# Gated and two-layer cross-attention on eight cores: the first stage reordered on every queue

## The chip, the cores and the metric

The kernel runs as one program on the 8 cores of one Trainium2 chip; each core computes 128 of the 1,024 rows of the output, and the cores exchange nothing. A core has five engines with their own queues: PE (matrix products, with PEld for its weight loads), DVE, ACT, POOL and SP, which here only issues DMAs. The metric is the device time of the slowest core in microseconds.

## The reference

For each of 4 batches, `x` is 256 rows of 256, and `ctx` is 256 rows of 256. Everything is float32.

```
a   = layer_norm(ctx) * gamma + beta                    # gated stage: 16 heads of 16
x   = x + tanh(gate) * (softmax(x Wq.T (a Wk.T).T / 4) (a Wv.T)) Wo.T     # masked by mask
for layer in (1, 2):                                    # 16 heads of 128
    h  = layer_norm(x) * scale + offset
    q, k, v = h wq + bq,  ctx wk + bk,  ctx wv + bv
    k, v    = k with a row bias_k,  v with a row bias_v          # 257 keys
    x  = x + softmax(q k.T / sqrt(128)) v wo + bo
h = layer_norm(x) * scale + offset
out = x + gelu(h w_fc1 + b_fc1) w_fc2 + b_fc2
```

## The kernel before, in words

Heads are taken in pairs: 8 pairs in the gated stage, 8 in each layer. Keys and values of both layers depend on `ctx` alone, so their projections are spread as "fills" of PE time over the whole program: `(K, p)` is the keys of pair p, `(V, n, tt)` the values of quad n (two pairs) for half of the tokens. The tables `GATED_FILL`, `END_FILL` and `STEP_FILL` say which fill stands in which step. In the gated stage, step k of PE's loop does the transposes of pair k-2, the fill of step k, the scores of pair k, and every second step values and output of earlier pairs. In a layer, step p does scores of pair p, transposes of p-1, its fill, the queries of p+2, output of p-2 and values of p-1.

Projections with `wk`, `wv` and `wo` are done in three passes over a high and a low part. ACT copies a half of a weight quad to the high part (`splits_hi`, L717), POOL subtracts for the low part (`splits_lo`, L1081; the first half of the first value quad is DVE's, L975), and PE waits for the low part. The tables `ACT_HI` and `POOL_LO` say before which step; -11 is the gated stage's step 0, -1 its last round and 0 the first step of layer 1. For `wo` DVE makes the high part (L918) and POOL the low (L1089).

SP issues every DMA from one queue in a fixed order, first a written list (L354 to L370), then a list sorted by step: a weight quad is issued when the buffer that it needs has been split (`done_at`), the rows `beta` at the step in `BETA_AT`, a half of `wo` two steps ahead of its use. SP waits in order, so a load whose buffer isn't free holds all behind it. `beta` is the bias of the values, computed on POOL from `bv_s` (L1097), written to HBM as `beta_rows` (L365) and read back into all 128 partitions from its one row (L327).

In the first stage PE runs 10 warming products on zeros, transposes the context and `x`, then the normalised context; `q0`, the first half of the gated keys, all gated values, the scores of pair 0. DVE's maxima of pair 0 (L953) stand behind the mask and behind DVE's own weight split; ACT's first exponentials (L726) stand behind the split of the first value quad, which stands behind `kbH` (L784), which needs POOL's chain: `beta_s`, three operations on the mask, then `kb_d` and `kb_s`. Products of a projection go to one of three banks of PSUM in turn (`take_bank`), and a bank is free when its last reader, ACT or DVE, is done.

## Time and profile before

| | before |
|---|---|
| time, median of 2 runs | 154.16 us (153.62 to 154.7) |
| the profiled execution's own time | 154.96 us |
| its span, slowest core (core 3) | 153.2 us |
| spans of the eight cores | 147.6 to 153.2 us |
| PE / DVE / ACT / POOL busy | 93% / 68% / 67% / 48% |
| DMA moved per core | 23.58 MB, 154 GB/s over the span |

Busy shares are means over stages with different limits, so the rows further down are read by stage. A busy PE isn't a PE at its peak, since products overlap; the time from one product's start to the next one's is the better measure. The time lies 1.76 us above the span of the slowest core.

### The profile page before, as it was taken

What the parts mean: (1) busy time and instruction counts of PE and PEld (TensorE: products, weight loads), DVE (VectorE), ACT (ScalarE), POOL (GpSimd) and SP (SyncE); (2) the same over time, 40 slices, a digit from 0 to 9 for tenths busy, and PEclk for the clock granted to TensorE, in tenths of its full rate; (3) what the DMA queues carried; (4) which work ended last, traced back from release to release, by engine and by line L of the source; (5) the groups of instructions that cost most, each with busy time, mean ns of one, the idle gap of its engine ahead of it and who ended that gap; (6) DMA issues with size and microseconds to landing.
All of it is one profiled execution on the core that took longest, in us unless ns stands there. A gap on an engine that the chain in (4) does not pass through costs nothing.

```text
span 153.2 us, 3307 instructions; the slowest of 8 cores (147.6 to 153.2 us)
## 1 busy us (share of the span) xinstructions
PE 143.1 (93%) x1094; PEld 130.1 (85%) x1094; DVE 103.5 (68%) x325; ACT 102.2 (67%) x276; POOL 73.7 (48%) x81
## 2 busy tenths in 40 slices
PE   7994999999999999999499999999998999999992
PEld 7972778778689999999389999998997999979992
DVE  1653756787655698774398965648989997853471
ACT  3553947997777499699457746756888665636550
POOL 3066583688360078658296970004869965300000
PEclk9999689999999999999999999999999999999999
DMA  4998998679869198886966994007589212000000
GB/s 152 158 275 225 165 198 269 67 174 309 256 141 365 55 266 81 168 291 101 307 220 159 211 297 164 0 0 265 216 89 245 85 68 68 4 0 0 4 0 34
DMA packets 8689, 23.58 MB, mean 154 GB/s; under 512 B 1104, under 2 KB 1488, under 8 KB 8416
## 3 DMA queue, kind: packets, MB, share of 16 engines
q1 hardware_dynamic: 8672, 23.36, 58.6%
q8 instruction: 9, 0.15, 0.4%
q14 instruction: 8, 0.07, 0.1%
HBM read 23.21 MB, written 0.15 MB: 153 GB/s over the span
## 4 chain that ended last, share of the span: by engine, by line
PE 51%; DMA 14%; DVE 9%; ACT 9%; issue 7%; POOL 5%; SPq 2%; ACTq 0%; DVEq 0%
DMA wo_raw<-wo 11%; PE ring L267 7%; PE ring L268 7%; PE ring L269 7%; PE ring L431 5%; PE a_ps L593 5%; ACT pr L726 5%; PE pt_ps L502 4%; DMA bv_s<-bv_rows 3%; DVE pr L878 3%; PE ring L675 2%; PE sc L445 2%; PE o_ps L267 2%; PE o_ps L269 2%; PE o_ps L268 2%
## 5 line engine op out<-in xcount | busy, mean ns | idle before, releaser
L1089 POOL TENSOR_TENSOR woL<-wo_raw,woH 128x512 fp32r<-128x512 f32 x15 | 19.2, 1279 | 32.1 <-DVE woH L918 32.1
L1081 POOL TENSOR_TENSOR wkL<-wk_raw,wkH 128x512 fp32r<-128x512 f32 x16 | 20.6, 1306 | 7.4 <-ACT wkH L717 7.2
L1081 POOL TENSOR_TENSOR wvL<-wv_raw,wvH 128x512 fp32r<-128x512 f32 x15 | 19.5, 1311 | 9.5 <-ACT wvH L717 9.5
L878 DVE TENSOR_SCALAR_CACHE_REDUCE pr<-pr,rs 128x256 f32<-128x256 f32 x48 | 21.1, 477 | 0.8
L734 ACT ACTIVATE pt<-pt_ps 128x512 f32<-128x512 f32 x24 | 14.3, 595 | 7.6 <-PE pt_ps L502 7.4
L502 PE MATMUL pt_ps<-ident,pr 128*128 128x128 f32 x96 | 15.6, 286 | 3.8 <-DVE pr L878 3.4
L267 PE MATMUL ring<-ctxH,wkH 128*128 128x256 f32 x64 | 19.0, 298 | 0.0
L268 PE MATMUL ring<-ctxL,wkH 128*128 128x256 f32 x64 | 17.9, 279 | 0.0
L269 PE MATMUL ring<-ctxH,wkL 128*128 128x256 f32 x64 | 17.9, 279 | 0.0
L502 PEld LDWEIGHTS pt_ps<-ident,pr 128*128 128x128 f32 x96 | 10.9, 144 | 7.3 <-DVE pr L878 6.6
L726 ACT ACTIVATE pr<-sc,nb 128x257 f32<-128x257 f32 x32 | 14.9, 476 | 3.1 <-DVE nb L871 2.8
L431 PE MATMUL ring<-hT,wq_raw 128*128 128x128 f32 x128 | 16.9, 275 | 0.0
L894 DVE SCALAR_TENSOR_TENSOR kL<-ring,kH 128x512 fp32r<-128x512 f32 x16 | 11.0, 689 | 7.6 <-ACT kH L741 7.5
L593 PE MATMUL a_ps<-pt,v 128*128 128x128 f32 x120 | 16.0, 276 | 0.0
L761 ACT ACTIVATE aH<-a_ps,prm 128x128 fp32r<-128x128 f32 x30 | 9.4, 366 | 9.8 <-PE a_ps L593 9.8
L431 PEld LDWEIGHTS ring<-hT,wq_raw 128*128 128x128 f32 x128 | 15.7, 191 | 0.2
L593 PEld LDWEIGHTS a_ps<-pt,v 128*128 128x128 f32 x120 | 14.7, 191 | 0.3 <-issue 0.2
L267 PE MATMUL ring<-wvH,ctxH 128*128 128x512 f32 x32 | 14.3, 448 | 0.0
L918 DVE CAST woH<-wo_raw 128x512 fp32r<-128x512 f32 x15 | 9.9, 660 | 5.3 <-DMA wo_raw<-wo 5.2
L268 PE MATMUL ring<-wvL,ctxH 128*128 128x512 f32 x32 | 13.1, 410 | 0.0
L269 PE MATMUL ring<-wvH,ctxL 128*128 128x512 f32 x32 | 13.1, 410 | 0.0
L871 DVE TENSOR_REDUCE nb<-sc 128x2 f32<-128x514 f32 x16 | 11.0, 685 | 1.9 <-PE sc L269 1.8
(129 smaller groups left out, 376.3 us busy)
## 6 DMA issues: line engine op xcount, KB each, us to landing
wv_raw<-wv SPq DMA_DIRECT2D x8, 512.0 KB, 8.3
wk_raw<-wk SPq DMA_DIRECT2D x8, 512.0 KB, 7.9
wq_raw<-wq SPq DMA_DIRECT2D x8, 512.0 KB, 7.9
wo_raw<-wo SPq DMA_DIRECT2D x16, 256.0 KB, 5.6
beta<-beta_rows SPq DMA_DIRECT2D x8, 256.0 KB, 7.2
w_s<-w SPq DMA_DIRECT2D x2, 1024.0 KB, 8.6
w0o_s<-w0o SPq DMA_DIRECT2D x1, 512.0 KB, 7.9
rows_b<-out_rows SPq DMA_DIRECT2D x1, 384.0 KB, 9.7
```

The lines of the kernel that those rows point to most:

```text
L267: pe.matmul(dst, lhs[0], rhs[0], start=first, stop=False)
L268: pe.matmul(dst, lhs[0], rhs[1], start=False, stop=False)
L269: return pe.matmul(dst, lhs[1], rhs[0], start=False, stop=last)
L431: mm = pe.matmul(dst[:, h * P:(h + 1) * P], wq_raw[:, n % 2, c:c + HD], hT[:, kt, :], start=kt == 0, stop=kt == KT - 1)
L502: mm = pe.transpose(pt_ps[:, c:c + P], pr[:, s % 2, h, tt * P:(tt + 1) * P], ident[:, :])
L593: mm = pe.matmul(heads_bank(p, h), v[:, n % VSLOTS, tt, hh * HD:(hh + 1) * HD], pt[:, (G0 + p) % PT_SLOTS, (h * TT + tt) * P:(h * TT + tt ...
L726: e = act.activation(pr[:, s % 2, h, 0:width], src[:, h, 0:width], ACT.Exp, bias=nb[:, s % 2, h:h + 1], scale=scale, accum_out=sm[:, s % 2 ...
L734: act.activation(pt[:, s % PT_SLOTS, :], pt_ps[:, :], ACT.Copy).then_inc(pt_cp, 1)
L871: dve.tensor_reduce(nb[:, s % 2, :], sc[:, :, 0:TOK], AX_X, ALU.max, negate=True).then_inc(s_max, 1)
L878: t = dve.tensor_scalar(pr[:, s % 2, h, 0:SEQ], pr[:, s % 2, h, 0:SEQ], rs[:, s % 2, h:h + 1], None, ALU.mult, ALU.add, accum_out=told[:, ...
L1081: pool.tensor_tensor(half(flat(lo[:, n % WSLOTS]), h), half(raw[:, n % 2, :], h), as_f32(half(flat(hi[:, n % WSLOTS]), h)), ALU.subtract). ...
L1089: pool.tensor_tensor(half(flat(woL[:, n % 2]), h), half(wo_raw[:, :], h), as_f32(half(flat(woH[:, n % 2]), h)), ALU.subtract).then_inc(wo_ ...
```

## The change

The first stage is put in another order on every queue.

- SP: `x` and the parameters `prm` come before the gated query weights, the gated value weights directly behind the gated key weights, then the first key quad in two halves (one for each pair), the write of `beta_rows`, and only then value weights. Mask and bias rows are issued by ACT at its start. The gated output weights come ahead of the second `beta`.
- `beta_rows` is written in 8 copies, and partitions 16c to 16c+15 read copy c. The sum for it is laid out on 32 partitions instead of 8.
- Fills: the first two key projections go to steps 0 and 1 of the gated stage, ahead of the first values. Each later fill of the gated stage and the norm moves with it, so that layer 1's steps 0 to 4 hold three fills instead of four (step 4 holds none).
- Key weights are split by pair, so that a projection waits for its half alone. The high and the low split share one table. DVE makes no weight split any more. The keys have 5 slots instead of 4.
- PE: 5 warming products instead of 10, and 2 behind the transposes of `x`; gated values in two halves around the scores of pair 0.
- ACT: the affine step and `q0` ahead of the context's high part; first key split ahead of `kbH`, tanh behind it; exponentials of pair 0 ahead of the loop. POOL: two mask operations instead of three.
- The last norm's transposes are done in two halves, each with its own bank and wait, with 2 warming products instead of 4 behind them.

On SP at the program's start, the queue stood as follows; `wk` and `wv` are the key and value weights of quads 0 and 1 in this order, `w0q`, `w0k`, `w0v`, `w0o` the gated stage's weights.

```order
L354 DMA c_rows<-ctx_rows 128x512
L355 DMA w0q_s<-w0q 128x512
L356 DMA x<-x_rows 128x256
L357 DMA prm<-cols 128x155
L358 DMA w0k_s<-w0k 128x512
L359 DMA mask<-mask_rows 128x256
L360 DMA bv_s<-bv_rows 8x1024
L361 DMA w0v_s<-w0v 128x512
L313 DMA wv_raw<-wv 128x1024
L319 DMA wk_raw<-wk 128x1024
L365 DMA beta_rows<-beta_s 8x512
L313 DMA wv_raw<-wv 128x1024
```

Now it stands so, the two halves of a key quad in one row.

```order
L364 DMA c_rows<-ctx_rows 128x512
L365 DMA x<-x_rows 128x256
L366 DMA prm<-cols 128x155
L367 DMA w0q_s<-w0q 128x512
L368 DMA w0k_s<-w0k 128x512
L369 DMA w0v_s<-w0v 128x512
L328 DMA wk_raw<-wk 128x2x256 x2
L373 DMA beta_rows<-beta_s 32x8x128
L319 DMA wv_raw<-wv 128x1024
L337 DMA beta<-beta_rows 128x1x512
L328 DMA wk_raw<-wk 128x2x256 x2
```

The key weights of quad 0 moved ahead of the value weights, and the write of `beta_rows`, with SP's wait for POOL, moved ahead of all value weights; the second key quad now stands behind the first `beta`, whose issue waits until the write has landed.

On ACT, from the first gated key split on to the third exponentials; `pr` rows are exponentials, `kH` high parts of projected keys.

```order
L698 ACTIVATE k0H<-ring 128x256
L784 ACTIVATE kbH<-kb_s 128x32
L717 ACTIVATE wvH<-wv_raw 128x512 x2
L726 ACTIVATE pr,sm<-s,nb 128x256 x2
L698 ACTIVATE k0H<-ring 128x256
L717 ACTIVATE wkH<-wk_raw 128x512 x2
L726 ACTIVATE pr,sm<-s,nb 128x256 x2
L734 ACTIVATE pt<-pt_ps 128x512
L717 ACTIVATE wvH<-wv_raw 128x512
L726 ACTIVATE pr,sm<-s,nb 128x256 x2
```

The same place now:

```order
L712 ACTIVATE k0H<-ring 128x256
L805 ACTIVATE ctxH<-o_ps 128x512
L736 ACTIVATE wkH<-wk_raw 128x2x256 x2
L808 ACTIVATE kbH<-kb_s 128x32
L809 ACTIVATE prm<-prm 128x1
L746 ACTIVATE pr,sm<-s,nb 128x256 x2
L736 ACTIVATE wvH<-wv_raw 128x512 x2
L712 ACTIVATE k0H<-ring 128x256
L761 ACTIVATE kH<-ring 128x2x256
L736 ACTIVATE wkH<-wk_raw 128x2x256
L746 ACTIVATE pr,sm<-s,nb 128x256 x2
```

The split of the second key quad's first half (the last `wkH` row) now stands ahead of the second exponentials; before, that quad was split three pairs later.

On SP in layer 1, from the queries' third weight quad on: `wo` rows are the halves of output weights (quad 1 first and second half, then quad 2 first half), `wv` at the end is quad 6.

```order
L333 DMA wq_raw<-wq 128x1024
L319 DMA wk_raw<-wk 128x1024
L339 DMA wo_raw<-wo 128x512
L327 DMA beta<-beta_rows 128x512
L319 DMA wk_raw<-wk 128x1024
L339 DMA wo_raw<-wo 128x512
L333 DMA wq_raw<-wq 128x1024
L327 DMA beta<-beta_rows 128x512
L339 DMA wo_raw<-wo 128x512
L313 DMA wv_raw<-wv 128x1024
```

The same place now:

```order
L343 DMA wq_raw<-wq 128x1024
L325 DMA wk_raw<-wk 128x1024
L349 DMA wo_raw<-wo 128x512
L337 DMA beta<-beta_rows 128x1x512
L349 DMA wo_raw<-wo 128x512
L343 DMA wq_raw<-wq 128x1024
L349 DMA wo_raw<-wo 128x512
L319 DMA wv_raw<-wv 128x1024
```

A key quad and the sixth `beta` no longer stand between the first `wo` half of quad 1 and that of quad 2.

The core of the diff:

```diff
-WARM_UP = 10
+WARM_UP = 5
+KSLOTS = 5
-GATED_FILL = {1: [(V, 0, 0)], 2: [(V, 0, 1)], 3: [(K, 0)], 4: [(K, 1)], 5: [(V, 1, 0)], 6: [(V, 1, 1)], 7: [(K, 2)],
-              8: [(K, 3)], 9: [(V, 2, 0)]}
+GATED_FILL = {0: [(K, 0)], 1: [(K, 1)], 2: [(V, 0, 0)], 3: [(V, 0, 1)], 4: [(K, 2)], 5: [(K, 3)], 6: [(V, 1, 0)],
+              7: [(V, 1, 1)], 8: [(K, 4)], 9: [(K, 5)]}
...
-    0: [(K, 6)], 1: [(K, 7)], 2: [(K, 8)], 3: [], 4: [(K, 9)], 5: [(V, 4, 0)], 6: [(V, 4, 1)], 7: [(V, 5, 0)],
+    0: [(K, 8)], 1: [(K, 9)], 2: [(V, 3, 1)], 3: [], 4: [], 5: [(V, 4, 0)], 6: [(V, 4, 1)], 7: [(V, 5, 0)],
...
-BETA_AT = {2: -8, 3: -5, 4: 0, 5: 1, 6: 7, 7: 9}
+BETA_AT = {2: -7, 3: -4, 4: 0, 5: 3, 6: 7, 7: 9}
-ACT_HI = {-12: [(V, 0, 0), (V, 0, 1)], -10: [(K, 0, 0), (K, 0, 1)], -9: [(V, 1, 0)], -8: [(V, 1, 1)],
...
+SPLITS = {-12: [(K, 0, 0), (K, 0, 1)], -11: [(V, 0, 0), (V, 0, 1)], -10: [(K, 1, 0)], -9: [(K, 1, 1)],
+          -8: [(V, 1, 0)], -7: [(V, 1, 1)], -6: [(K, 2, 0), (K, 2, 1)], -5: [(V, 2, 0)], -4: [(V, 2, 1)],
+          -3: [(K, 3, 0), (K, 3, 1)], -2: [(V, 3, 0), (V, 3, 1)], -1: [(K, 4, 0), (K, 4, 1)],
...
             # SP
+            def load_wk_pair(n, h):
+                sp.dma_start(weight_half(K, quad_view(wk_raw[:, n, :]), h),
+                             weight_half(K, quad_view(wk[n]), h)).then_inc(d_wk_pair[n][h], 16)
...
-                src = beta_rows[n]
-                sp.dma_start(beta[:, n % 2, :], bass.AP(tensor=src.tensor, offset=src.offset,
-                                                        ap=[[0, P], [1, QW]])).then_inc(d_beta[n % 2], 16)
+                src = beta_rows[0, n]
+                sp.dma_start(beta[:, n % 2, :], bass.AP(tensor=src.tensor, offset=src.offset, ap=[
+                    [QUADS * QW, BCOPIES], [0, P // BCOPIES], [1, QW]])).then_inc(d_beta[n % 2], 16)
...
+            sp.wait_ge(beta_done, 1)
+            sp.dma_start(bass.AP(tensor=beta_rows.tensor, offset=beta_rows.offset, ap=[
+                [BW, BPARTS], [QUADS * QW, BCOPIES], [1, BW]]),
+                beta_s[:, :].unsqueeze(1).to_broadcast([BPARTS, BCOPIES, BW])).then_inc(d_rows_out, 16)
             load_wv(0)
-            load_wk(0)
-            sp.wait_ge(beta_done, 1)
-            sp.dma_start(beta_rows, beta_s[:, :]).then_inc(d_rows_out, 16)
+            load_beta(0)
+            load_wk_pair(1, 0)
+            load_wk_pair(1, 1)
             load_wv(1)
             sp.dma_start(flat(w0o_s[:, :, :]), w0o).then_inc(d_w0o, 16)
-            load_beta(0)
-            load_wk(1)
             load_beta(1)
             # PE
-                pe.wait_ge(wk_lo[n % WSLOTS], split_count(n, 2))
+                pe.wait_ge(wk_lo[n % WSLOTS], split_count(n, p % 2 + 1))
...
             gated_keys(0)
-            gated_rows()
+            gated_rows(0)
+            gated_scores(0)
+            gated_rows(1)
+            gated_keys(1)
+            pe.wait_ge(c_lo, 1)
...
             keep_warm(9)
-            norm_transposes(NORMS - 1)
-            keep_warm(4)
+            for kt in range(KT):
+                pe.wait_ge(ln_xn, TT + NORMS - 1 + kt)
+                pe.transpose((pt_ps, a_ps)[kt][:, 0:P], xn[:, kt * P:(kt + 1) * P], ident[:, :]).then_inc(ln_tr, 1)
+            keep_warm(2)
             # ACT, at its start
+            for i in range(2):
+                act.dma_start(bv_s[:, i, :], bass.AP(tensor=bv_rows.tensor, offset=bv_rows.offset + i * QW, ap=[
+                    [2 * QW, QUADS], [BW, QW // BW], [1, BW]])).then_inc(d_bv, 16)
+            act.dma_start(mask8[:, :], mask_rows).then_inc(d_mask, 16)
             # DVE
+            mask_queries(0)
+            gated_keys_lo(0)
+            mask_queries(1)
             dve.wait_ge(c_hi, 1)
...
-            mask_queries()
-            gated_keys_lo(0)
-
-            dve.wait_ge(wv_hi[0], 1)
-            dve.tensor_tensor(half(flat(wvL[:, 0]), 0), half(wv_raw[:, 0, :], 0), as_f32(half(flat(wvH[:, 0]), 0)),
-                              ALU.subtract).then_inc(wv_lo[0], 1)
             dve.wait_ge(mask_ready, 1)
```

## Rows read from the trace of the kernel before

**Rows 1.** Cores: span, and mean granted TensorE clock as a share of full speed.
```profile
core 1: 150.7 us, clock 0.977
...
core 3: 153.2 us, clock 0.989
...
core 5: 147.6 us, clock 0.998
```

**Rows 2.** Stretches of core 3: start:end, length, busy per engine, clock, DMA share, GB/s.
```profile
2.00:15.90 13.90, 11.39 (x64) 9.65 (x62) 6.74 (x19) 6.19 (x17) 5.96 (x9) 1.00 0.92 231
15.90:20.90 5.00, 5.00 (x18) 3.61 (x16) 3.14 (x16) 3.94 (x12) 3.22 (x3) 0.66 0.96 171
20.90:44.50 23.60, 23.44 (x211) 18.74 (x211) 16.74 (x64) 19.11 (x51) 14.58 (x20) 1.00 0.78 197
51.70:95.50 43.80, 41.23 (x328) 39.37 (x327) 32.09 (x96) 31.74 (x89) 27.88 (x29) 1.00 0.78 200
```

**Rows 3.** Timeline of core 3, first stage: start, length, engine, line, operation [idle before].
```profile
11.39 0.38 PE L517 MATMUL sc<-k0H,q0mH 32*128 32x256 f32 x2
...
13.14 0.23 ACT L784 ACTIVATE kbH<-kb_s 128x32 fp32r<-128x32 f32 x1 [2.99 <-POOL kb_s L1109]
13.28 1.13 ACT L717 ACTIVATE wvH<-wv_raw 128x512 fp32r<-128x512 f32 x2
...
14.54 0.42 DVE L953 CUSTOM_DVE_ANT_0 s<-sc,maskb 128x256 f32<-128x256 f32 x1
...
15.91 0.50 PE L267 MATMUL ring<-wvH,ctxH 128*128 128x512 f32 x1
...
20.92 0.39 PE L517 MATMUL sc<-k0H,q0mH 32*128 32x256 f32 x2
```

**Rows 4.** Timeline of SP's queue on core 3: two of its first DMAs.
```profile
4.05 0.35 SPq L361 DMA_DIRECT2D w0v_s<-w0v  x1
...
13.70 0.43 SPq L319 DMA_DIRECT2D wk_raw<-wk  x1
```

**Rows 5.** DMA issues of core 3: count, KB each, median us from issue to landing.
```profile
wo_raw<-wo SPq DMA_DIRECT2D x16, 256.0 KB, 5.6
beta<-beta_rows SPq DMA_DIRECT2D x8, 256.0 KB, 7.2
...
w0v_s<-w0v SPq DMA_DIRECT2D x1, 256.0 KB, 5.3
...
prm<-cols SPq DMA_DIRECT2D x1, 77.5 KB, 5.2
```

**Rows 6.** DMA issues between 13.6 and 14 us: the second key quad.
```profile
wk_raw<-wk SPq DMA_DIRECT2D x1, 512.0 KB, 9.1
```

**Rows 7.** Costliest groups of the page: busy and mean ns, idle before and its releaser.
```profile
L1081 POOL TENSOR_TENSOR wkL<-wk_raw,wkH 128x512 fp32r<-128x512 f32 x16 | 20.6, 1306 | 7.4 <-ACT wkH L717 7.2
...
L878 DVE TENSOR_SCALAR_CACHE_REDUCE pr<-pr,rs 128x256 f32<-128x256 f32 x48 | 21.1, 477 | 0.8
...
L894 DVE SCALAR_TENSOR_TENSOR kL<-ring,kH 128x512 fp32r<-128x512 f32 x16 | 11.0, 689 | 7.6 <-ACT kH L741 7.5
```

**Rows 8.** Timeline, PE of core 5: first scores of layer 1's steps 3 to 5.
```profile
62.64 0.36 PE L267 MATMUL sc<-kH,qH 128*128 128x258 f32 x1
...
66.29 0.36 PE L267 MATMUL sc<-kH,qH 128*128 128x258 f32 x1
...
71.36 0.37 PE L267 MATMUL sc<-kH,qH 128*128 128x258 f32 x1
```

**Rows 9.** Timeline of core 3: scores of layer 1's steps 5 and 6, DVE between.
```profile
73.50 0.37 PE L267 MATMUL sc<-kH,qH 128*128 128x258 f32 x1
...
75.23 0.43 DVE L918 CAST woH<-wo_raw 128x512 fp32r<-128x512 f32 x1 [4.48 <-DMA wo_raw<-wo]
...
81.02 0.37 PE L267 MATMUL sc<-kH,qH 128*128 128x258 f32 x1
```

**Rows 10.** Timeline of core 3 at the last norm.
```profile
143.18 0.73 DVE L1048 TENSOR_SCALAR hT<-pt_ps,prm 128x128 f32<-128x128 f32 x2 [0.53 <-PE pt_ps L398]
```

More of the change, by code:

```diff
@@ L223, in build_program @@
         d_bv, d_rows_out = sem("d_bv"), sem("d_rows_out")
+        d_wk_pair = [[sem(f"d_wk{n}_pair{h}") for h in range(2)] for n in range(2)]
         d_wo = [sem(f"d_wo{h}") for h in range(2)]
@@ L664, in _ @@
             keep_warm(9)
-            norm_transposes(NORMS - 1)
-            keep_warm(4)
+            for kt in range(KT):
+                pe.wait_ge(ln_xn, TT + NORMS - 1 + kt)
+                pe.transpose((pt_ps, a_ps)[kt][:, 0:P], xn[:, kt * P:(kt + 1) * P], ident[:, :]).then_inc(ln_tr, 1)
+            keep_warm(2)
             pe.wait_ge(d_w1, 16)
@@ L960, in _ @@
             dve.memset(eps[:, :], EPS).then_inc(consts, 1)
-            norm(0, [c_rows[:, t, :] for t in range(TT)], [c_n[:, t, :] for t in range(TT)], 0)
+            dve.wait_ge(d_crows, 16)
+            norm_stats([c_rows[:, t, :] for t in range(TT)], 0)
+            norm_root(0, TT)
+            norm_scale(0, [c_rows[:, t, :] for t in range(TT)], [c_n[:, t, :] for t in range(TT)])
             dve.wait_ge(x_tr, 1)
@@ L1003, in _ @@
                 dve.wait_ge(x_add, l + 1)
[L1004 removed]
+                norm_stats([x[:, :]], TT + l)
+                norm_root(l + 1, 1)
+                norm_scale(l + 1, [x[:, :]], [xn[:, :]])
                 fill_lo(END_FILL[l]["output"] + END_FILL[l]["norm"])
@@ L1076, in splits_lo @@
             def splits_lo(step):
-                for kind, n, h in POOL_LO.get(step, []):
+                for kind, n, h in SPLITS.get(step, []):
                     raw, hi, lo, ready, done = {
@@ L1116, in _ @@
                     pool.wait_ge(kb_lo, 1)
-                    for n in range(VSLOTS):
+                    for n in range(KSLOTS):
                         key_bias(n)
```

146 lines of the change are left out of this document (74 added, 72 removed).

## The prediction, on record before the changed kernel ran

> **What bounds the kernel now.** I read the cores first, since the slowest sets the time: spans run from 147.6 us (core 5) to 153.2 us (core 3), and the shortest is the one whose clock stayed up, 0.998 against 0.989 and 0.977 [rows 1]. Then the stretches of core 3 [rows 2], in columns PE, PEld, DVE, ACT, POOL. From 20.9 to 44.5 us PE is busy for 23.44 of 23.60 us: there a microsecond won ahead of it is won at the end, as long as nothing new stalls. In layer 1 (51.7 to 95.5) 2.6 us of PE are idle. From 2 to 15.9 us PE isn't the bound: DMA is busy for 0.92 at 231 GB/s, and products wait for what it brings. From 15.9 to 20.9 PE is busy throughout at a mean clock of 0.66, so that the five microseconds hold 3.3 us of work at full speed.
>
> The timeline of the first stage shows why the fills start late [rows 3]. The scores of pair 0 start at 11.39 us, but DVE takes their maxima at 14.54 only: it stands behind a weight split, that behind ACT's split at 13.28, that behind `kbH` at 13.14, which waited 2.99 us for POOL. The first fill begins at 15.91, and the scores of pair 2, my mark for the end of the start, at 20.92.
>
> Then layer 1. Core 5's step 3, which has no fill, lasts 66.29 - 62.64 = 3.65 us, its step 4 with one 71.36 - 66.29 = 5.07 us [rows 8]. A fill costs 1.42 us there, with nothing hidden. Core 3's step 5 lasts 81.02 - 73.50 = 7.52 us, since DVE stood for 4.48 us before a half of `wo` [rows 9]: 2.45 us more than the 5.07.
>
> **The change, part by part.** *Start.* The gated value weights land at 4.05 + 5.3 = 9.35 us [rows 4, 5]. The same bytes stand ahead of them now, only mask and bias rows come by another queue, so I keep 9.35. The first half of the key quad, 262 KB at 231 GB/s [rows 2], lands 1.13 us later, at 10.5; ACT splits it in 1.13 / 2 = 0.57 us [rows 3] and POOL in 1.31 [rows 7]: the first fill can start at 12.4 us, 3.5 us before 15.91. Of these 3.5 us not all arrives. The fill takes 1.42, the scores of pair 1 about 0.6 (an estimate, from a pass of 0.38 in rows 3, of three that overlap), then DVE in its order: maxima 2 x 0.42 [rows 3], normalising pair 0 in 2 x 0.48 with a reciprocal, some 1.1 [rows 7], the low part of the key fill 0.69 [rows 7], the low part of the second gated key half about 0.4 (256 wide like the maxima). Only this last one frees the bank for the first value fill, which PE reaches earlier: 12.4 + 1.42 + 0.6 + 0.84 + 1.1 + 0.69 + 0.4 = 17.45. The second key fill is hidden in that. After the value fill the scores of pair 2 start at 18.9.
>
> One wait is new. ACT's exponentials of pair 1 stand behind the split of the second key quad's first half. Its issue waits for the first `beta`, and that for the write of `beta_rows`, as before; there it was issued at 13.70 [rows 4] and landed 9.1 us later [rows 6], behind two loads that now stand behind it. From issue to landing it is bounded by 2.3 us (512 KB with its `beta` at 231 GB/s) and 9.1; I take 3.5, near the lower end, since the queue ahead has drained. So it lands at 17.2; split 0.57, exponentials about 1.0 (twice a split), normalising 1.1: PE can transpose pair 1 at 19.9, and reaches it at 18.9 + 0.6 = 19.5. That costs 0.4. The start ends as if at 19.3 instead of 20.92: **1.6 us** gained, between 0 (weights as late as now, or the clock down again) and 2.9 (a half key quad and `beta` 1 us earlier).
>
> *What moves with it.* Three DMA issues on ACT lie ahead of its first norm step, for which it waits anyway. The parameters, 5.2 us from issue to landing [rows 5], are issued earlier; the gated keys still wait for their own weights behind them, so I cost it at nothing. Five fewer warming products free PE before the context is there: nothing, as long as the clock comes up. Ten instead of eight small copies on POOL for the fifth key slot: beside PE's fills. In the gated stage ACT splits two halves and copies two key fills more, some 4 x 0.57 = 2.3 us, and POOL splits three halves more, 3.9 us; ACT is busy for 19.11 of 23.60 us and POOL for 14.58 [rows 2], so both stay below PE. If that cover goes, it is ACT's that goes first, and costs up to what it adds.
>
> *A fill less in layer 1.* Steps 0 to 4 hold three fills instead of four, and step 4 becomes one without: 5.07 - 3.65 = **1.42 us** [rows 8]. The fill itself now lies in the gated stage's steps 0 and 1, in the 3.5 us that the start had over.
>
> *The stall for `wo`.* The half that core 3 waited for stood behind a key quad and the sixth `beta`; both moved away. 768 KB at 200 GB/s [rows 2] are 3.9 us, against a stall worth **2.45 us** [rows 9]. I take all of it; the ends are 0 and 2.45.
>
> Here a rule bears. The rows give a `beta` 7.2 us from issue to landing, and a half of `wo` with the same 256 KB 5.6 us [rows 5]; I take no gain from the copies. By the Trainium skill (DMA: Bandwidth & Descriptors, section "Why a DMA increments its semaphore by 16 and not by 1") such a DMA runs on the largest number of the 16 engines that divides the slowest dimension of both patterns, and the new source's is 8. By it a `beta` holds eight engines for twice as long; by the rows it costs nothing more. No row here shows which.
>
> *The end.* The last norm's `hT` waited 0.53 us for both transposes and took 0.73 for two halves [rows 10]. Now the first half is transposed while DVE makes the second, and two warming products fewer stand in PE's way: half of 0.73, **0.35 us**, between 0 and 0.53.
>
> The sum goes against the profiled execution: 154.96 - 1.6 - 1.42 - 2.45 - 0.35 = 149.1 us. Without core 3's stall core 1 would be next: 150.7 + 1.76 - 1.6 - 1.42 - 0.35 = 149.1, the same. The profiled execution lies 0.8 us above the median of 154.16, which would put the sum at 148.3 if all of it held; I keep **149.1 us**.
>
> **The rivals.**
> 1. *The clock falls again.* PE still idles between its first products and the first fill. For it: two of the three cores shown lost clock [rows 1], core 3 to a mean of 0.66 for 5 us, behind a stretch in which PE idled for 13.90 - 11.39 = 2.5 us [rows 2]. Against it: the fills start 3.5 us earlier, which takes most of that idle time away. Price: 5.0 x 0.34 = 1.7 us on the core that sets the time: 150.8 us. By the Trainium skill (TensorE: Matmul & The Clock Gate, Part 1) the throttled clock is the default and activity lifts it; that speaks against fewer warming products.
> 2. *A `beta` on eight engines.* If one runs at half the rate, the 262 KB ahead of the second key quad take 2.3 instead of 1.1 us, and the exponentials of pair 1 come 1.1 us later: 150.2 us. This is the rule above, as a wait of this kernel.
> 3. *The stall in layer 1 stays*, as the queue is shifted and not shorter: 149.1 + 2.45 = 151.5 us. For it: DMA is busy for 0.78 there [rows 2].
> 4. *Slower: ACT stands for the second key quad.* If its first half lands as late as the quad does now, 13.70 + 9.1 = 22.8 us [rows 4, 6], pair 1 is transposed at 22.8 + 0.57 + 1.0 + 1.1 = 25.5 instead of 19.9: 5.6 us lost, 154.7 us. It makes the kernel slower from a landing at 22.3 on, and by more than 2% from 25.3 on. Against it: two loads that were ahead are now behind.
> 5. *Better*: `beta` comes faster from eight copies than from one row, so that no wait is left before the exponentials and the start gains its upper 2.9 us: 149.1 - 1.3 = 147.8, and 147.0 where the 0.8 us of the profiled execution above the median are no part of it.
>
> **How the numbers follow.** Chances: forecast 0.50 (147.8 to 150.4), clock 0.14, eight engines 0.08, stall 0.12, late key quad 0.06, better 0.10. The range of 146.8 to 152.0 leaves out most of the late key quad and part of the best. What 2% of 154.16 means, and what a measurement can tell here, is faster below 151.1 and slower above 157.2 us. Faster: the forecast, eight engines, the better case, most of the clock and a third of the stall, 0.80. Slower by over 2%: a third of the late quad and little else, 0.03. The rest, 0.17, is within.
>
> **What would show it.** In the changed profile the first fill is of keys and starts near 12.4 us; maxima of pair 0 near 11; the scores of pair 2 near 19; a step 4 of 3.65 us; no DVE wait of microseconds before `wo` in step 4; granted clock of 1.00 between 12 and 20 us. I am wrong if the first key half lands after 12 us, if ACT's row of the second key quad's split has microseconds of idle time before it, or if the gated stage from the scores of pair 2 on lasts longer than the 23.6 us of now.

## The result and the profile after

The changed kernel takes 157.61 us (median of 11 runs) against 154.87 us of the kernel before (10 runs). The ratio is 1.0166, with an interval from 1.0113 to 1.0218: slower, by 1.1 to 2.2%. Some executions of either kernel are disturbed, the worst to 168 and 170 us; ratios here and below compare undisturbed executions alone.

The cores of the profiled execution (158.22 us), as in [rows 1]: span and mean granted clock.

```profile
core 0: 154.9 us, clock 0.987
...
core 2: 156.4 us, clock 0.967
...
core 5: 146.2 us, clock 1.000
core 6: 146.9 us, clock 1.000
core 7: 152.9 us, clock 0.978
```

The fastest core gained 1.4 us on the fastest of before (147.6), the slowest lost 3.2 us on the slowest of before (153.2). So there are two readings to make: what the plan gave where nothing stood in its way, and what stood in its way on the others. The stretches of core 2, as in [rows 2]: up to the first fill, up to the scores of pair 2, of pair 3, up to the addition behind the gated stage. Columns after start:end are length, busy PE, PEld, DVE, ACT, POOL, clock, DMA share, GB/s.

```profile
2.00:14.94 12.94, 10.85 (x53) 8.98 (x51) 5.79 (x18) 6.13 (x17) 3.88 (x8) 0.87 0.73 192
14.94:21.61 6.67, 6.13 (x42) 4.84 (x41) 2.96 (x12) 2.35 (x6) 3.56 (x4) 1.00 0.92 184
21.61:28.01 6.40, 3.83 (x17) 2.60 (x16) 3.40 (x15) 5.19 (x14) 4.10 (x13) 0.78 0.74 283
28.01:49.23 21.22, 21.10 (x195) 17.14 (x195) 14.76 (x54) 17.08 (x46) 12.46 (x11) 0.98 0.69 201
```

And core 5 from the scores of pair 2 to the same addition:

```profile
19.06:42.78 23.72, 23.36 (x211) 18.68 (x211) 17.73 (x68) 20.30 (x55) 15.42 (x22) 1.00 0.78 234
```

From pair 2 on the gated stage lasts 27.62 us on core 2 and 23.72 on core 5. Nearly all of the difference is in the third stretch: from the scores of pair 2 to those of pair 3 core 2 needs 6.40 us, in which PE is busy for 3.83; core 5 needs 2.86, and the eight cores of before needed 2.55 or 2.56.

What core 2 waits for there stands in ACT's timeline (start, length, and in brackets the idle time before and what ended it), and what PE then does in PE's.

```profile
16.69 0.60 ACT L761 ACTIVATE kH<-ring 128x512 fp32r<-128x512 f32 x1
22.00 0.63 ACT L736 ACTIVATE wkH<-wk_raw 128x512 fp32r<-128x512 f32 x1 [4.72 <-DMA wk_raw<-wk]
22.54 0.49 ACT L746 ACTIVATE pr<-s,nb 128x256 f32<-128x256 f32 x1
```

```profile
21.61 0.38 PE L527 MATMUL sc<-k0H,q0mH 32*128 32x256 f32 x2
...
24.79 0.73 PE L513 MATMUL pt_ps<-ident,pr 128*128 128x128 f32 x4 [2.57 <-DVE pr L903]
...
28.01 0.58 PE L527 MATMUL sc<-k0H,q0mH 32*128 32x256 f32 x2
```

ACT stands for 4.72 us before the split of the second key quad's first half, the exponentials of pair 1 stand behind it, and PE can transpose pair 1 at 24.79 us only. Right behind the idle time the granted clock falls: it is 1.00 from 24.8 to 25.2 us and 0.50, the lower of its two levels (1.2 instead of 2.4 GHz), from 25.3 to 28.6. So the value fill behind the transposes runs at 0.63 us a product instead of 0.39, and from these transposes to the scores of pair 3 core 2 needs 3.22 us. Core 1, whose clock stays up there, needs 2.00. Some 1.2 of the 6.40 us are the clock's, then, as a consequence of the wait.

Why the quad is late, on SP's queue of core 2:

```profile
7.11 0.34 SPq L373 DMA_DIRECT2D beta_rows<-beta_s  x1
7.49 0.45 SPq L319 DMA_DIRECT2D wv_raw<-wv  x1
12.22 0.73 SPq L337 DMA_DIRECT2D beta<-beta_rows  x1
12.99 1.23 SPq L328 DMA_DIRECT2D wk_raw<-wk  x2
```

SP issues nothing from 7.9 to 12.2 us: it waits until the write of `beta_rows` has landed. Hardly anything queued is left by then, and the engines run dry, as the stretches of core 4 show (same columns; its write lands at 13.10 us, the first `beta` is issued at 13.12, and the engines are busy again from 16 us on):

```profile
12.00:14.00 2.00, 1.84 (x12) 1.25 (x12) 1.78 (x6) 1.92 (x6) 0.73 (x1) 1.00 0.17 66
14.00:16.00 2.00, 2.00 (x15) 1.84 (x14) 1.03 (x3) 1.62 (x6) 2.00 (x3) 1.00 0.02 4
16.00:18.00 2.00, 2.00 (x19) 1.73 (x18) 0.66 (x3) 1.38 (x3) 1.93 (x3) 1.00 0.78 128
```

Then the first `beta` goes ahead of the key quad, whose first half takes 9.0 us from issue to landing on core 2. On core 5 it is issued at 12.10 us and lands at 17.11. Over the eight cores it is issued at 12.1 to 13.9 us and takes 5.0 to 9.0 us, 7.3 in the mean, and ACT stands before its split on all of them, for 2.4 to 5.4 us.

Two more places cost time. On all eight cores the way from the addition of `x` to layer 1's first scores grew from 7.18 to 7.72 us. In core 5's DVE and POOL timelines:

```profile
44.49 1.14 DVE L889 TENSOR_SCALAR xn<-x,ln_mv,ln_rstd 128x256 f32<-128x256 f32 x1
```

```profile
42.95 2.53 POOL L1110 TENSOR_TENSOR wkL<-wk_raw,wkH 128x512 fp32r<-128x512 f32 x2
```

The same operation of DVE took 0.41 us on each core before, when POOL was through with its subtraction at that point. Now it ends 0.15 us after POOL's second subtraction on each of the eight cores (45.63 and 45.48 us on core 5). And at the end of layer 1, cores 0 and 2 need 19.96 and 21.49 us from the last scores of the layer to the first of the next; all cores of before needed 17.8. On core 2 DVE waits there for a half of `wo` of quad 3:

```profile
87.87 0.43 DVE L943 CAST woH<-wo_raw 128x512 fp32r<-128x512 f32 x1 [3.27 <-DMA wo_raw<-wo]
```

The gains of the plan are there too. Layer 1's step 4 on core 2, from scores to scores, is 76.76 - 73.12 = 3.64 us, against the 5.07 of [rows 8], and so it is on every core; the next step takes 5.15 to 5.17 on every core, without the stall of [rows 9]:

```profile
73.12 0.37 PE L264 MATMUL sc<-kH,qH 128*128 128x258 f32 x1
...
76.76 0.36 PE L264 MATMUL sc<-kH,qH 128*128 128x258 f32 x1
```

The last norm, which answers to [rows 10]:

```profile
145.63 0.73 DVE L1072 TENSOR_SCALAR xn<-o_ps,ln_mv,ln_rstd 128x128 f32<-128x128 f32 x2
146.54 0.41 DVE L1077 TENSOR_SCALAR hT<-pt_ps,prm 128x128 f32<-128x128 f32 x1 [0.18 <-PE pt_ps L679]
146.87 0.40 DVE L1077 TENSOR_SCALAR hT<-a_ps,prm 128x128 f32<-128x128 f32 x1
```

DVE waits 0.18 instead of 0.53 us. From the last warming products on, the end takes 12.21 instead of 12.48 us.

The balance of the slowest core against the slowest of before, piece by piece: scores of pair 2 at 21.61 against 20.92 us, +0.69; gated stage 27.62 against 23.59, +4.03; to layer 1, +0.55; layer 1's first seven steps 29.13 against 33.51, -4.38; end of layer 1, 21.49 against 17.81, +3.68; layer 2's steps, -1.03; the end, -0.28. Together +3.26, which is the difference of the spans, 156.43 - 153.17.

### The profile page after: what moved, and what is told of

Read it like the earlier page. It is cut to its first block, busy times and chain, and to the rows that moved or that the text cites. A ratio compares the mean times of both kernels' runs of the same rounds, so it can differ in the third digit from the quotient of the medians.

```text
span 156.4 us, 3289 instructions; the slowest of 8 cores (146.2 to 156.4 us)
## 1 busy us (share of the span) xinstructions
PE 144.4 (92%) x1084; PEld 130.3 (83%) x1084; DVE 104.0 (66%) x325; ACT 101.9 (65%) x276; POOL 72.7 (46%) x81
## 4 chain that ended last, share of the span: by engine, by line
PE 60%; DMA 17%; DVE 8%; issue 5%; ACT 5%; POOL 3%; SPq 0%; ACTq 0%; DVEq 0%
PE ring L443 7%; PE ring L264 7%; PE ring L265 7%; PE ring L266 7%; PE a_ps L605 6%; PE pt_ps L513 6%; DMA wk_raw<-wk 6%; DMA wo_raw<-wo 6%; DMA beta_rows<-beta_s 3%; ACT pr L746 3%; DVE pr L903 3%; DMA bv_s<-bv_rows 3%; PE o_ps L264 2%; PE ring L689 2%; PE o_ps L265 2%
## 5 line engine op out<-in xcount | busy, mean ns | idle before, releaser
L1110 POOL TENSOR_TENSOR wkL<-wk_raw,wkH 128x512 fp32r<-128x512 f32 x16 | 20.5, 1295 | 13.2 <-ACT wkH L736 13.2
L1110 POOL TENSOR_TENSOR wvL<-wv_raw,wvH 128x512 fp32r<-128x512 f32 x16 | 20.8, 1308 | 10.2 <-ACT wvH L736 10.2
L265 PE MATMUL ring<-ctxL,wkH 128*128 128x256 f32 x64 | 17.8, 279 | 0.0
L266 PE MATMUL ring<-ctxH,wkL 128*128 128x256 f32 x64 | 17.8, 279 | 0.0
L513 PEld LDWEIGHTS pt_ps<-ident,pr 128*128 128x128 f32 x96 | 10.6, 141 | 8.5 <-DVE pr L903 7.6
L746 ACT ACTIVATE pr<-sc,nb 128x257 f32<-128x257 f32 x32 | 14.9, 475 | 4.0 <-DVE nb L896 3.7
L266 PE MATMUL ring<-wvH,ctxL 128*128 128x512 f32 x32 | 13.6, 425 | 0.0
L936 DVE SCALAR_TENSOR_TENSOR aL<-a_ps,prm,aH 128x128 fp32r<-128x128 f32 x30 | 9.1, 345 | 6.4 <-ACT aH L781 6.3
L736 ACT ACTIVATE wkH<-wk_raw 128x512 fp32r<-128x512 f32 x16 | 9.4, 629 | 4.7 <-DMA wk_raw<-wk 4.7
```

Source lines behind the costliest of these rows:

```text
L265: pe.matmul(dst, lhs[0], rhs[1], start=False, stop=False)
L266: return pe.matmul(dst, lhs[1], rhs[0], start=False, stop=last)
L513: mm = pe.transpose(pt_ps[:, c:c + P], pr[:, s % 2, h, tt * P:(tt + 1) * P], ident[:, :])
L746: e = act.activation(pr[:, s % 2, h, 0:width], src[:, h, 0:width], ACT.Exp, bias=nb[:, s % 2, h:h + 1], scale=scale, accum_out=sm[:, s % 2 ...
L1110: pool.tensor_tensor(weight_half(kind, lo[:, n % WSLOTS], h), weight_half(kind, quad_view(raw[:, n % 2, :]), h), as_f32(weight_half(kind, ...
```

## The experiments

Time ratios are against the kernel before in the same job, with the 95% interval. "Pair 2 to 3" is the time between their scores, "end of layer 1" that from its last scores to the next layer's first, each over the eight cores of the kernel's profiled execution.

### Where the second key quad stands: wk1_first, split_late, warm10

wk1_first moves the two loads ahead of the wait for the landed write:

```diff
-            load_beta(0)
             load_wk_pair(1, 0)
             load_wk_pair(1, 1)
+            load_beta(0)
```

> The two loads of the second key quad are issued ahead of the first beta, so they no longer wait for the write of beta_rows. Theory (ACT stands for the second key quad, because its issue waits for the landed write): its first half lands by 15 us instead of 17 to 22, ACT's split of it shows no idle time before it, scores of pair 2 to pair 3 take about 2.9 us on every core instead of 5.1 to 7.1, and the time falls by about 4 us, to 153 to 154 us, below the kernel before. Rival (the cores' bandwidth is what lacks, and the order only chooses who waits): another wait of the same size appears, for beta or for the second value quad, and the time stays at 156 to 158 us.

Measured: 0.9973 (0.9938 to 1.0007). The quad's first half lands at 13.6 to 16.8 us; on core 2 ACT's split starts without idle time before it:

```profile
15.54 0.62 ACT L736 ACTIVATE wkH<-wk_raw 128x512 fp32r<-128x512 f32 x1
16.42 0.51 ACT L746 ACTIVATE pr<-s,nb 128x256 f32<-128x256 f32 x1 [0.25 <-DVE nb L975]
```

Pair 2 to 3 takes 2.53 to 2.55 us on every core, and the granted clock stays at 0.999 and 1.000 of full speed. So the theory of the queue holds for the start, and 1.9% of the time hangs on the place of two DMA issues. What the edit changed is the issue, at 7.9 to 8.6 us; from issue to landing the half still takes 5.7 to 8.2 us. And it isn't all: four cores now need 18.8 to 19.9 us at the end of layer 1. On core 4:

```profile
82.54 0.43 DVE L943 CAST woH<-wo_raw 128x512 fp32r<-128x512 f32 x1 [2.53 <-DMA wo_raw<-wo]
```

split_late leaves the loads and moves the split instead:

```diff
-SPLITS = {-12: [(K, 0, 0), (K, 0, 1)], -11: [(V, 0, 0), (V, 0, 1)], -10: [(K, 1, 0)], -9: [(K, 1, 1)],
+SPLITS = {-12: [(K, 0, 0), (K, 0, 1)], -11: [(V, 0, 0), (V, 0, 1)], -9: [(K, 1, 0), (K, 1, 1)],
```

> ACT's and POOL's split of the second key quad's first half stands one step later, behind the exponentials of pair 1; the loads stay where they are. Theory (the loss is that exponentials of pair 1 stand behind this split): exponentials of pair 1 come at about 18 us, PE goes on with pair 1 at once, the split of a quad that lands at 22 us holds at most the exponentials of pair 2, and 3 of the some 4 us are won: 154 to 155 us. Rival (bandwidth): the wait turns up one step later in full, 157 us.

Measured: 0.9987 (0.9931 to 1.0043). Pair 2 to 3 takes 2.54 or 2.55 us on every core: the quad is as late as before, 16.7 to 22.5 us, but fewer operations stand behind it. Part of the wait turns up a step later, as on core 4:

```profile
22.49 0.63 ACT L736 ACTIVATE wkH<-wk_raw 128x512 fp32r<-128x512 f32 x1 [3.20 <-DMA wk_raw<-wk]
23.66 0.63 ACT L736 ACTIVATE wkH<-wk_raw 128x512 fp32r<-128x512 f32 x1 [0.53 <-DMA wk_raw<-wk]
```

From pair 3 to pair 4 six cores take 4.0 to 5.9 us, the other two 3.2, and four cores need 19.5 to 21.5 us at the end of layer 1. That it is the order on ACT, and not the transfer by itself, that cost the time at pair 1, both edits say.

warm10 takes the warming products back:

```diff
-WARM_UP = 5
+WARM_UP = 10
```

> Ten warming products instead of five at the program's start, all else as changed. Clock theory: the granted clock no longer falls to a half from 8.2 to 11.6 us on four cores, scores of pair 0 start at 11.0 to 11.4 us there instead of 12.7. Since the second key quad sets when pair 1 goes on, the theory of the late quad expects no more than 0.5 us from it, 157 to 158 us; if the clock is the main cause it is 155 us or less.

Measured: 1.0177 (1.008 to 1.0274), as the changed kernel. The granted clock doesn't fall to a half before 12 us on any core, the scores of pair 0 start at 9.9 to 11.4 us instead of 10.2 to 12.8, and then pair 2 to 3 takes up to 8.1 us: the quad sets the time, whenever PE arrives. So the loss is there without the early fall of the clock. Whether ten products prevent that fall isn't shown, since wk1_first and beta_row, with five, don't have it either. The later fall, behind ACT's wait, stays on five cores, as in the changed kernel.

### On how many engines a beta runs: beta_row, copies16, copies4, before_copies8

beta_row reads one row into all partitions, as the kernel before did:

```diff
-                    [QUADS * QW, BCOPIES], [0, P // BCOPIES], [1, QW]])).then_inc(d_beta[n % 2], 16)
+                    [0, P], [1, QW]])).then_inc(d_beta[n % 2], 16)
```

> beta is read from one row by all 128 partitions as before the change, all else as changed. Rival theory (a beta on eight engines): its 16 packets on an engine become 8, about 2 us less at the 257 ns that a 2 KB packet took on core 2, so the second key quad lands 2 us earlier, the 4.7 us of ACT's idle time fall to 2.7, the waits for wo at the end of layer 1 on cores 0 and 2 go, and the time is about 155.5 us. Theory of the queue's order alone: the issue still waits for the landed write, ACT still stands for more than 4 us, and the time stays at 157 to 158 us.

Measured: 0.9927 (0.9886 to 0.9969), 2.4% below the changed kernel. Each theory missed a part. The second key quad's first half lands at 17.9 to 20.1 us instead of 17.1 to 22.2, but from its issue it takes 7.3 us in the mean as before, and ACT stands for it nearly as long, 2.7 to 4.6 us. On core 2:

```profile
19.69 0.63 ACT L736 ACTIVATE wkH<-wk_raw 128x512 fp32r<-128x512 f32 x1 [4.64 <-DMA wk_raw<-wk]
```

Pair 2 to 3 takes 3.1 to 6.1 us. What went is the wait for `wo`: the end of layer 1 takes 17.7 to 17.9 us on all eight cores.

copies16 and copies4 change the number of copies; here the first:

```diff
-BW, BCOPIES = P, 8
+BW, BCOPIES = P, 16
```

> Sixteen copies of the rows instead of eight, partitions 8c to 8c+7 read copy c; queue and all else as changed. Theory (a beta runs on as many engines as there are copies): the second key quad's first half lands at 18.5 to 20.5 us as with one row, no core waits at the end of layer 1, and the time is 152 to 153.5 us. Rival (reading from copies is slow by itself, or one row is fast by itself): 156 to 158 us, and the second key quad lands at 21 to 22 us.

Measured: 1.0023 (0.9971 to 1.0075), with no wait at the end of layer 1 (17.7 to 17.9 us on all cores). ACT still stands for the second key quad, for 0.4 to 4.4 us, and the 152 to 153.5 us expected were not reached: the lowest run is 153.31.

> Four copies instead of eight, partitions 32c to 32c+31 read copy c; queue and all else as changed. Theory (as many engines as copies): each of four engines has 32 packets of a beta instead of 16, 3 to 5 us more at 0.2 to 0.3 us each, the second key quad lands at 24 to 27 us, ACT stands for 8 us instead of 4.7, the waits for wo grow, and the time is 161 to 166 us. Rival (the number of engines doesn't matter): 157 us.

Measured: 162.8 to 173.77 us (4 runs), against 154.23 us. In the profiled execution, that of 162.8 us, pair 2 to 3 takes 3.9 to 10.0 us. The second key quad's first half lands at 18.8 to 24.8 us, where 24 to 27 were expected. DMA issues of core 2 in the three kernels, from the first `beta` on, KB and us to landing; copies4 first, then the changed kernel, then copies16:

```profile
wk_raw<-wk SPq DMA_DIRECT2D x2, 256.0 KB, 10.9
...
beta<-beta_rows SPq DMA_DIRECT2D x1, 256.0 KB
```

```profile
wk_raw<-wk SPq DMA_DIRECT2D x2, 256.0 KB, 9.0
...
beta<-beta_rows SPq DMA_DIRECT2D x1, 256.0 KB
```

```profile
wk_raw<-wk SPq DMA_DIRECT2D x2, 256.0 KB, 7.0
...
beta<-beta_rows SPq DMA_DIRECT2D x1, 256.0 KB, 5.9
```

With 4, 8 and 16 copies the quad behind the `beta` takes 10.9, 9.0 and 7.0 us, and the pause before ACT's split on core 2 is 6.13, 4.72 and 4.43 us. That is one core of eight. Over all of them the quad's first half takes 9.2 us in the mean behind 4 copies (6.8 to 11.3), 7.3 behind 8 (5.0 to 9.0), 6.5 behind 16 (4.9 to 7.4) and 7.3 behind one row (6.0 to 8.3). So 4 copies cost this load time; between 8, 16 and one row its landing doesn't decide.

How widely a `beta` is spread shows in the packets of the traces, 128 of 2 KB for each: of the first `beta`, at most 6 or 7 run at one time with 4 copies, 9 to 11 with 8, 13 to 18 with 16 and 10 to 19 with one row. A `beta` from 16 copies or from one row has a landing time in the profile, one from 4 or 8 copies has none, which goes with fewer engines reporting. That is the rule of the Trainium skill cited in the prediction (DMA: Bandwidth & Descriptors, section "Why a DMA increments its semaphore by 16 and not by 1"): the largest number up to 16 that divides the slowest dimension of source and destination, here the number of copies, and 16 for one row read by 128 partitions. Packets and landing times agree with it in each of the four kernels. Whether one row is better than 16 copies, as 0.9927 and 1.0023 would have it, the runs leave open; with the other order (both and both16 below) the intervals overlap.

before_copies8 makes the same edit alone in the kernel before:

```diff
-        beta_rows = nc.dram_tensor("beta_rows", (QUADS, QW), F32).ap()
+        beta_rows = nc.dram_tensor("beta_rows", (8, QUADS, QW), F32).ap()
...
-                                                        ap=[[0, P], [1, QW]])).then_inc(d_beta[n % 2], 16)
+                                                        ap=[[QUADS * QW, 8], [0, P // 8], [1, QW]])).then_inc(...)
```

> The kernel before, with only the write of eight copies and the read of beta from them. Theory (two losses): its start barely changes, since the second key quad is split three pairs later there; the waits for wo in layer 1 grow and a wait of 1.5 to 3.5 us turns up at the end of layer 1 on some cores: 155 to 157 us against 153.4. Rival (eight engines cost only through ACT's wait for the second key quad): the same as before within 0.5 us.

Measured: 0.9997 (0.9953 to 1.004): nothing. My theory missed here. The second key quad lands at 22.6 to 24.0 us, later than after the change, and nobody waits, since it is split three pairs later; and layer 1 has a fill, 1.42 us, more of PE time in which `wo` can land. So eight engines cost nothing where there is cover; that this fill is the cover is my reading, which no run tests.

### Both edits, and what is left: both, both16, both_oldstart, both_xn, best

both has the edits of wk1_first and of beta_row; both16 has sixteen copies instead of one row.

> Second key quad ahead of the first beta, and beta read from one row by all 128 partitions; all else as changed. Theory (two separate losses: the place in SP's queue sets the start, the eight engines of a beta set the waits for wo at the end of layer 1): scores of pair 3 start at 21.5 to 23.5 us on every core, the last step of layer 1 to the first scores of layer 2 takes 17.7 to 17.9 us on every core, and the time is 148 to 150 us, some 2.5% below each of the two edits alone. Rival (one loss, which either edit removes): 152 to 153 us, as with either alone.

Measured: 0.9819 (0.977 to 0.9868), 151.98 us against 154.23. Pair 2 to 3 takes 2.54 or 2.55 us on every core, and one core waits at the end of layer 1 (18.97 us). So there are two losses: 1.9% and 2.4% below the changed kernel each alone, 3.4% together. The time expected, 148 to 150 us, was not reached. Nor do the scores of pair 3 come at 21.5 to 23.5 us, but at 22.2 to 27.5: the scores of pair 0 start at 10.7 to 13.8 us, and on cores 0 and 3 the granted clock then falls (0.50 from 12.5 to 19 us on core 0).

> Second key quad ahead of the first beta, and sixteen copies of the rows instead of eight. Theory (only the number of engines counts): no wait for wo at the end of layer 1 and the time of both, 0.979 to 0.985 of before. Rival (one row is faster than copies by itself, as the 1% between the two edits alone could mean): 0.99 of before.

Measured: 0.9865 (0.9779 to 0.995); no wait at the end of layer 1 on any core. It can't be told from both.

both_oldstart puts the first loads back in their old order:

```diff
+            sp.dma_start(flat(w0q_s[:, :, :]), w0q).then_inc(d_w0q, 16)
             sp.dma_start(x[:, :], x_rows).then_inc(d_x, 16)
             sp.dma_start(prm[:, :], cols).then_inc(d_prm, 16)
-            sp.dma_start(flat(w0q_s[:, :, :]), w0q).then_inc(d_w0q, 16)
             sp.dma_start(flat(w0k_s[:, :, :]), w0k).then_inc(d_w0k, 16)
+            for i in range(2):
+                sp.dma_start(bv_s[:, i, :], bass.AP(tensor=bv_rows.tensor, offset=bv_rows.offset + i * QW, ap=[
+                    [2 * QW, QUADS], [BW, QW // BW], [1, BW]])).then_inc(d_bv, 16)
+            sp.dma_start(mask8[:, :], mask_rows).then_inc(d_mask, 16)
...
             load_table(ACT.Sqrt, 0)
-            for i in range(2):
-                act.dma_start(bv_s[:, i, :], bass.AP(tensor=bv_rows.tensor, offset=bv_rows.offset + i * QW, ap=[
-                    [2 * QW, QUADS], [BW, QW // BW], [1, BW]])).then_inc(d_bv, 16)
-            act.dma_start(mask8[:, :], mask_rows).then_inc(d_mask, 16)
```

> As both, with the first loads on SP in the order of the kernel before: gated query weights second, x, parameters, gated key weights, mask and bias rows from SP's queue again. Theory (the new order of the first loads gives nothing, since a product waits for the last of these loads in either): the same as both within 0.5 us, 0.979 to 0.985 of before. Rival 1 (the new order is a gain): scores of pair 0 come about 1 us later and the ratio is 0.988. Rival 2 (it is a loss, through the gated query weights): 1 us earlier on the late cores, 0.976.

Measured: 0.9855 (0.9806 to 0.9905), at the edge of what was expected for no effect; scores of pair 0 at 10.6 to 12.5 us, in both_xn, with the new order, at 10.7 to 12.7. The new order of the first loads neither gained nor lost what these runs can tell.

both_xn lets POOL begin the fifth key quad's subtraction when DVE has written the normalised rows:

```diff
             for k in range(-GATED_AT):
+                if GATED_AT + k == -1:
+                    pool.wait_ge(ln_xn, TT + 1)
                 splits_lo(GATED_AT + k)
```

> As both (second key quad ahead of the first beta, beta read from one row), and POOL's subtraction of the fifth key quad waits for DVE's normalised rows of layer 1. Theory (DVE's normalisation took 1.14 instead of 0.41 us on all cores because POOL subtracts beside it): it takes 0.41 us again, from the addition of x to the first scores of layer 1 it is 7.2 us instead of 7.7, and the time falls by 0.5 us against both, to 0.978 of before. Rival (DVE's longer time has another cause, or the fifth key quad then comes late for the fill of layer 1's step 0): 1.14 us stays, or step 0 grows, and the ratio stays at 0.982.

Measured: 0.987 (0.9785 to 0.9954). The mechanism is shown, on core 5:

```profile
46.24 0.41 DVE L889 TENSOR_SCALAR xn<-x,ln_mv,ln_rstd 128x256 f32<-128x256 f32 x1
```

It is 0.41 us on all eight cores and the way to layer 1 7.18 us again. The 0.54 us are not to be seen in the time: four cores of this execution need 18.8 to 19.0 us at the end of layer 1, with one-row `beta` too. The Trainium skill (SBUF — State Buffer, section "SBUF: two separate sides") says that POOL and DVE, in a mode that uses two ports, share a pair of ports, which the one that starts first holds for its whole instruction. The row of 1.14 us, which ends 0.15 us after POOL's, and that of 0.41 without POOL agree; whether this operation runs in such a mode no row shows.

best is both_xn with the write of `beta_rows` issued by ACT behind its first norm step instead of by SP.

> As both_xn, and the write of the beta rows is issued by ACT behind its first norm step instead of by SP behind the first key quad. Theory (the write lands late because it stands in SP's queue, and SP, which waits for it, leaves the DMA engines dry from 14 to 18 us): it lands at about 10 us instead of 12 to 13.5, the first beta is issued 2 us earlier, what follows it lands earlier, and the time is 0.5 to 1 us below both_xn, 0.972 to 0.975 of before. Rival (nothing waits for what stands behind beta any more): the same as both_xn.

Measured: 0.9794 (0.9722 to 0.9867). The step it was built on missed. On core 5 the write, issued on ACT's queue, landed later, not earlier:

```profile
beta_rows<-beta_s ACTq DMA_DIRECT2D x1, 128.0 KB, 7.9
```

Issued at 7.0 us, it lands at 14.9. By 6.3 us SP, which no longer stands, had issued a value quad and the second key quad ahead of it; they land at 13.4 to 15.1. Over the eight cores the write lands at 14.1 to 15.6 us, in both_xn at 12.1 to 12.9. The time can't be told from both.

### The wait at the end of layer 1: late7, xn_late7, xn_late7_beta, best_late7

The edit loads the last value and key quads, which are split in layer 2, behind the `wo` halves of quad 3; xn_late7 is both_xn with it, best_late7 best with it, and xn_late7_beta puts the sixth `beta` behind the first of these halves as well.

```diff
-                later += [(done_at[V, n - 2], load_wv, n), (BETA_AT[n], load_beta, n),
-                          (done_at[K, n - 2], load_wk, n), (2 * (n - 2) - 1, load_wq, n)]
+                later += [(done_at[V, n - 2] if n < 7 else 5.5, load_wv, n), (BETA_AT[n], load_beta, n),
+                          (done_at[K, n - 2] if n < 7 else 5.5, load_wk, n), (2 * (n - 2) - 1, load_wq, n)]
```

> The changed kernel with one edit: the last value quad and the last key quad are loaded behind the wo halves of quad 3 (step 5.5 instead of 3 and 4). Theory (the wait at the end of layer 1, 2.2 and 3.7 us on the two slowest cores, is for wo of quad 3, which stands behind loads that nobody needs yet): the last step of layer 1 to the first scores of layer 2 takes 17.7 to 17.9 us on all cores, the late second key quad stays, and the time is 154 to 155.5 us, 1.000 to 1.008 of before. Rival (that wait is contention of the cores at this time, in whatever order): it stays on some cores, ratio 1.012 to 1.02.

Measured: 1.0254 (1.0189 to 1.0319), not faster than the changed kernel. The end of layer 1 takes 17.7 to 17.8 us on all eight cores, so the wait went; but layer 2's step 12 then takes 6.1 to 10.5 us on four cores, where it took 5.05 to 5.54 (and 5.07 to 6.04 in the kernel before). The late second key quad stays: pair 2 to 3 takes 3.1 to 8.5 us.

> As both_xn, with the last value quad and the last key quad loaded behind the wo halves of quad 3. Theory of the order: 17.7 to 17.9 us on all cores, which were up to 19.0 on four cores of both_xn, and 0.970 to 0.977 of before. Rival (contention): still above 18.5 on some cores, 0.98 to 0.987.

Measured: 0.9793 (0.9732 to 0.9853). 17.7 to 18.0 us at the end of layer 1 on all cores, where both_xn had up to 19.04 on four. Step 12 takes 5.1 to 6.6 us, and on core 7, the slowest, PE waits for queries and DVE for `wo` there, both behind a `beta` (issues from 105 to 115 us):

```profile
wo_raw<-wo SPq DMA_DIRECT2D x2, 256.0 KB, 5.9
wq_raw<-wq SPq DMA_DIRECT2D x1, 512.0 KB, 9.6
beta<-beta_rows SPq DMA_DIRECT2D x1, 256.0 KB, 7.8
```

> As xn_late7, with the sixth beta behind the first wo half of quad 3 as well (step 4.5 instead of 3). Theory (the beta ahead of wo, 9 to 11 us from issue to landing on the cores that waited, is the load that holds it): wo of quad 3 lands another 1 to 2 us earlier, no waits, 0.970 to 0.975. Rival (then the values of quad 5 wait for the beta in step 7): step 7 grows above 4.2 us, or the last step does.

Measured: 0.9848 (0.9784 to 0.9911), and three cores of 18.4 to 18.9 us at the end of layer 1 again. No gain from it.

> As best (write of the beta rows issued by ACT), with the last value quad and the last key quad loaded behind the wo halves of quad 3. Theory of the order: no wait at the end of layer 1, where best had 19.7 and 21.2 us on two cores, and 0.965 to 0.975 of before. Rival: as best, 0.979.

Measured: 0.9789 (0.9738 to 0.9841), 151.05 us against 154.37, and 17.8 to 17.9 us at the end of layer 1. This is the version with the lowest ratio, 2.1% below the kernel before and 3.7% below the changed one. It, xn_late7, best and both can't be told apart.

So with other loads ahead of `wo` the wait at the end of layer 1 is gone in three of four kernels; in the fourth, xn_late7_beta, three cores have it again. Without this edit, 12 of 32 cores need more than 18.2 us there in the four kernels with eight copies (the changed one, wk1_first, split_late, warm10), and 8 of 56 in the seven with one row or 16 copies, three of which have no such core. Order and spread both bear on it, then, but with one profiled execution for each kernel contention among the cores isn't ruled out. And what the order held back is in part waited for in layer 2. Which core waits changes from execution to execution, and why the same load takes 5 us on one core and 9 on another stays open.

## Why the prediction was wrong

The forecast of 149.1 us failed, and its range with it. The rival on the other side, ACT standing for the second key quad, is what happened, on six of eight cores; I had given it 0.06.

1. **The step that failed** is the landing of the second key quad's first half. I bounded it by 2.3 and 9.1 us from issue and took 3.5, "since the queue ahead has drained". Measured: 5.0 us on cores 5 and 6, 7.2 to 9.0 on the others. Drained was right, and it was the trouble: the engines stood at 4 GB/s, the quad's issue had to wait for a landed write, and the first `beta` went ahead. That two loads had been moved behind it helped little. My lower end also counted bytes alone, with no time from issue to the first of them: `c_rows`, 256 KB with no load ahead of it, lands 2.8 us after its issue, and at 231 GB/s its bytes take 1.1. What followed from the landing was sized right: by my working PE transposes pair 1 at 21.98 + 0.57 + 1.0 + 1.1 = 24.65 us on core 2; it did at 24.79. That core 5's landing at 17.11 us meets my 17.2 is luck: I had it issued at 13.70 and landed 3.5 us later, it was issued at 12.10 and took 5.0. Why the half takes so long, behind a one-row `beta` too, stays open; wk1_first removed the wait by an earlier issue, not by a shorter landing.
2. **Eight engines** (rival 2) I priced at 1.1 us and gave 0.08. That a `beta` runs on fewer engines was right, the place was not: I asked only for the quad behind the first `beta`, which takes 7.3 us in the mean behind one row as behind eight copies. All eight `beta` loads run so, and taking it away was worth 2.4%; what its trace shows gone is the wait for `wo` at the end of layer 1.
3. **The start** was to give 1.6 us, and on no reading does it. I measured it on core 3, whose clock had fallen, as on five more of the eight cores before. Over the eight cores the scores of pair 2 start at 20.5 us in the mean before and at 20.8 after; in other kernels with this start the mean runs from 19.7 (wk1_first) to 22.2 (both). Core 5, whose clock stayed up, went from 19.30 to 19.06, and the working gave 18.9 for it: sized on such a core the gain is 0.2 us and not 1.6 (the fill of item 4, which moved there, is done by then). First fill at 12.4 (12.37 on core 5, to 14.98 on others), maxima near 11 (10.93, to 13.6) and scores near 19 (19.06, to 21.7) hold for core 5 alone. On the others the first loads land later than I kept them: the gated value weights at 9.05 us on core 5, but at 11.1 to 11.3 on cores 0, 4 and 7, against my 9.35. On core 0, whose clock is up until 24 us, PE waits for them before the scores of pair 0:

```profile
11.26 1.13 PE L502 MATMUL a_ps<-w0v_s,anT 128*128 128x256 f32 x4 [0.94 <-DMA w0v_s<-w0v]
```

4. **Step 4 without a fill**, 1.42 us: exact, 3.64 or 3.65 us instead of 5.07, on every core.
5. **The stall for `wo`**, 2.45 us: gone from step 5, as forecast, on every core. But at its full size it was one core's in one execution (three others had 0.4 to 0.8 us), and rival 3 was right in kind: a stall for `wo` came back at the end of layer 1, 2.2 and 3.7 us on two cores. The layer is shorter by a fill, and the loads in it aren't; that this is the reason is argued, not shown.
6. **The end**, 0.35 us: 0.27.
7. **Not in the sum**: 0.54 us before layer 1. I had counted POOL's added work as beside PE; it lies beside DVE as well, and there it isn't free.
8. **The clock** (rival 1) fell again on six cores: on four before 12 us, on five behind ACT's wait. warm10, without the early fall, is as slow, so that one didn't set the time. The later one follows from the wait and adds to it, some 1.2 us on core 2.

With the two losses removed (both), the rest of the plan gives 0.9819, so 2.8 us of the 5.8 that I had summed. The fill and the end give 1.7 of that, and the 0.54 us are lost again, so that start and stall, the two terms that I had read from the slowest core, gave some 1.65 us instead of 4.05. The next core without core 3's stall was also not core 1 but core 4, with 151.0 us, which would have put the sum at 149.4.

## What to carry to other kernels

Read each term of a gain on a core that nothing disturbed, and ask of the slowest core's stalls whether the other seven have them; a stall of one core in one execution isn't a term of the sum. When a wait for a landed write stands in a load queue, look at what stands behind it and when its reader comes, since moving the reader three steps earlier turns an idle wait into the bound. And where a stage is made shorter, its loads have less time: check the next wait for them before the gain is counted.
